# Attention pass of a graph kernel: running maxima by two segmented scans, one rescaled node for four tiles

**Profiler page.** The page is one execution under the profiler, slowest core; times in us unless marked ns, Lnnn a source line. Parts: engine busy times, 40 slices in busy tenths (PEclk is TensorE's granted clock), DMA queues, the critical chain, the costliest instruction groups (busy, mean ns, idle before and its releaser), DMA issues. The chain is left out here.

```text
span 11039.7 us, 154522 instructions
## 1 busy us (share of the span) xinstructions
PE 5751.5 (52%) x31516; PEld 5170.2 (47%) x31517; DVE 8065.8 (73%) x27541; ACT 3043.4 (28%) x8454; POOL 6759.1 (61%) x6962
## 2 busy tenths in 40 slices
PE   4445444447878777778744344444435444444441
PEld 4344434446767776767634333333334333333331
DVE  3787777779989999989856666666666666666666
ACT  0344344435555555555500111111110000000000
POOL 1777777765555555555500777777770577777772
PEclk7666666668888888888855555555556555555555
DMA  5787777862222222222300222222231122222223
GB/s 114 209 233 229 229 226 231 233 179 76 76 76 75 76 75 75 76 75 75 73 31 14 53 53 52 53 53 53 53 50 22 44 53 53 53 53 53 53 53 39
DMA packets 825585, 1007.06 MB, mean 91 GB/s; under 512 B 386393, under 2 KB 653237, under 8 KB 825464
## 3 DMA queue, kind: packets, MB, share of 16 engines
q0 software_dynamic: 276992, 682.58, 24.5%
q1 hardware_dynamic: 548471, 323.05, 10.1%
HBM read 754.65 MB, written 250.49 MB: 91 GB/s over the span
## 5 line engine op out<-in xcount | busy, mean ns | idle before, releaser
L1409 POOL DMA_INDIRECT c_g<-ltab,c_rec x3520 | 3343.1, 950 | 1981.1 <-issue 980.2
L1442 PE MATMUL c_psA<-c_g,c_hot 128*128 128x128 f32 x7040 | 1822.4, 440 | 2672.7 <-DVE c_hot L1487 2672.7
L1442 PEld LDWEIGHTS c_psA<-c_g,c_hot 128*128 128x128 f32 x7040 | 1567.5, 328 | 2927.6 <-DVE acc L1484 2860.1
L926 POOL DMA_INDIRECT a_g<-kvtab,a_row x1760 | 1736.4, 987 | 1359.4 <-ACT a_row L934 880.7
L517 POOL DMA_INDIRECT acc<-kvtab,ks x1664 | 1673.6, 1006 | 507.0 <-issue 501.5
L1462 DVE SCALAR_TENSOR_TENSOR c_junk<-iota,c_rec,regA 128x128 f32<-128x128 f32 x3520 | 1031.2, 349 | 1041.5 <-DMA c_g<-ltab,c_rec 1041.3
L1484 DVE TENSOR_TENSOR acc<-acc,c_psA 128x128 f32 x3520 | 994.5, 283 | 544.4 <-issue 505.0
L1417 ACT COPY c_rec<-records 128x8 f32 (+1 forms) x880 | 173.0, 197 | 3966.8 <-DVE c_hot L1487 3954.7
L1487 DVE TENSOR_SCALAR c_hot<-iota,c_rec,c_gate 128x128 f32<-128x128 f32 x3520 | 1226.9, 350 | 0.0
L949 ACT ACTIVATE a_sc<-a_miss,a_score 128x128 f32<-128x128 f32 x3520 | 1075.4, 389 | 29.7 <-DVE a_score L1044 13.1
L1104 DVE SCALAR_TENSOR_TENSOR acc<-acc,a_ex,a_psA 128x65 f32 x3520 | 829.9, 280 | 158.3 <-issue 140.5
(11 more groups left out here) (210 smaller groups left out, 9720.6 us busy)
## 6 DMA issues: line engine op xcount, KB each, us to landing
kvtab<-acc SPq DMA_DIRECT2D x416, 512.0 KB
c_g<-ltab,c_rec POOLq DMA_INDIRECT x3520
e_rec<-in_edge_attr SPq DMA_DIRECT2D x103, 512.0 KB
a_g<-kvtab,a_row POOLq DMA_INDIRECT x1760
acc<-kvtab,ks POOLq DMA_INDIRECT x1664
ltab<-s_trow SPq DMA_DIRECT2D x28, 451.5 KB
kvtab<-n_kv SPq DMA_DIRECT2D x14, 899.5 KB, 4.9
out<-x_res SPq DMA_DIRECT2D x1, 6208.0 KB
```

What stands on the lines that cost most here:

```text
L926: nc.gpsimd.indirect_dma_start(out=g[r][:, j, :], out_offset=None, in_=kvtab2, in_offset=bass.IndirectOffsetOnAxis(row[r][:, j:j + 1].bitc ...
L1409: nc.gpsimd.indirect_dma_start(out=g[r][:, j, :], out_offset=None, in_=ltab, in_offset=bass.IndirectOffsetOnAxis(rec[r][:, j, 0:1].bitcast ...
L1442: m = nc.tensor.matmul(psA[r][:, j * D:(j + 1) * D], hot[r % 2][:, j, :], g[r][:, j, 0:D], start=True, stop=True)
```

**Timings so far.**

- time before, median of 3 (lowest, highest): 11037.65 us (11034.19, 11041.47)
- the profiled execution: time, span: 11041.49 us, 11039.7 us
- PE, PEld busy: 5751.5 us (52%), 5170.2 us (47%)
- DVE (VectorE) busy: 8065.8 us (73%)
- ACT (ScalarE) busy: 3043.4 us (28%)
- POOL (GpSimd) busy: 6759.1 us (61%)

**Task.**

```python
    q = q_all[dst].reshape(-1, HEADS, CH)
    k = k_all[src].reshape(-1, HEADS, CH)
    v = v_all[src].reshape(-1, HEADS, CH)
    e = (edge_attr @ We).reshape(-1, HEADS, CH)
    k = k + e
    alpha = jnp.sum(q * k, axis=-1) / math.sqrt(CH)
    m = jax.ops.segment_max(alpha, dst, num_segments=N)
    ex = jnp.exp(alpha - m[dst])
    denom = jax.ops.segment_sum(ex, dst, num_segments=N)
    a = ex / (denom[dst] + 1e-16)
    out_e = (v + e) * a[:, :, None]
    out = jax.ops.segment_sum(out_e.reshape(-1, HEADS * CH), dst, num_segments=N)
```

**Change tried.** In the first pass, after the sort by destination, VectorE compares each sorted edge's node with that of the edge before it (shifted by one through DRAM) and stores a vector `breaks` in DRAM, -1e30 where a new node begins and 0 elsewhere. Four units are added to the sort's list of units.

In the attention pass the masked 128 x 128 score matrices, their eight transposes, the reduction over 1,024 columns and the running maxima per node go. In their place the 128 x 2 scores of each tile are turned to 2 x 128, one scan over 2 x 512 elements takes the prefix maximum that starts anew at each break, and a second scan runs over it backwards, so that each edge has the maximum of its node's run within the turn. Five small matrix products turn the maxima back, with the factor for the one node that may continue from the turn before. That factor reaches `acc` by two columns added to the first tile's sum (`VW` is 132); only the first tile's two heads are rescaled, the other three tiles are added 130 columns at a time. Each turn loads its 513 breaks by a DMA. Gathered rows and one-hot tiles have eight buffers in place of four, some PSUM tiles two in place of one, and the stagger is four turns. The core of the diff (GpSimd's gathers and the value rows' product on VectorE stay as they were but for the buffers):

```diff
+                act.wait_ge(unit_done, vector_units[u + 1])
+                act.dma_start(nodes[1:1 + P * SLOTS].rearrange("(p c) -> p c", c=SLOTS), node_now).then_inc(marked, 16)
+                act.dma_start(nodes[0:1].rearrange("(o c) -> o c", o=1), c["half_pi"][0:1, 0:1]).then_inc(marked, 16)
+                act.wait_ge(marked, 32)
+                act.dma_start(node_before, nodes[0:P * SLOTS].rearrange("(p c) -> p c", c=SLOTS)).then_inc(before_in, 16)
...
+                act.wait_ge(unit_done, vector_units[u + 1])
+                act.dma_start(breaks.rearrange("(p c) -> p c", c=SLOTS), node_now).then_inc(breaks_stored, 16)
...
+        def mark(u):
+            bits, other = Xi[stage_of[u] % 2], Xi[(stage_of[u] + 1) % 2]
+            us.then(nc.vector.tensor_scalar(other, bits, 18, None, ALU.arith_shift_right))
+            us.then(nc.vector.tensor_scalar(eid, bits, SLOTS * P - 1, None, ALU.bitwise_and))
+            us.then(nc.vector.tensor_scalar(eid, eid, float(P * COLS), float(1 << 14), ALU.is_ge, ALU.mult))
+            return nc.vector.tensor_tensor(node_now, other, eid, ALU.add)
+        def find_breaks(u):
+            dve.wait_ge(before_in, 16)
+            us.then(nc.vector.tensor_tensor(node_now, node_now, node_before, ALU.not_equal))
+            return nc.vector.tensor_scalar(node_now, node_now, NEG, None, ALU.mult)
...
+            if is_loop(q) or q >= 2:
+                sp.wait_ge(scanned, q - 1)
+            sp.dma_start(cut[r % 2][:], breaks[bass.ds(q * RUN, RUN + 1)].rearrange("(o d) -> o d", o=1).broadcast_to([HEADS, RUN + 1])).then_inc(cut_in[r % 2], 16)
...
-        def masked(q, r):
-            act.wait_ge(score_ready, q + 1)
-            act.wait_ge(miss_ready, q + 1)
-            wait_used(act, sc_turned, q)
-            for j in range(4):
-                for h in range(HEADS):
...
+        def alphas(q, r):
+            act.wait_ge(sum_ready, q + 1)
+            nc.scalar.activation(alpha[r % 2][:], psA[:, HEADS * HW:VW], ACT.Copy, bias=1.0, scale=1.0).then_inc(alpha_ready, 1)
...
+        def weights(q, r):
+            w = wv[r % 2]
+            act.wait_ge(dd_ready, q + 1)
+            used(act, sum_ready, q - 1)
+            nc.scalar.activation(faded[r % 2][:], fade_slot, ACT.Exp)
+            nc.scalar.activation(w[:, :, 0:HEADS * HW].rearrange("p t (h w) -> p t h w", h=HEADS)[:, :, :, CH], dd[r % 2][:], ACT.Exp).then_inc(ex_ready, 1)
+            act.wait_ge(ex_ready, q + 1)
+            nc.scalar.activation(w[0:1, 0, HEADS * HW:VW], faded[r % 2][:], ACT.Copy, bias=-1.0, scale=1.0).then_inc(faded_ready, 1)
...
+        def turn_scores(q, r):
+            pe.wait_ge(score_ready, q + 1)
+            used(pe, scanned, q)
+            for j in range(4):
+                m = nc.tensor.transpose(psS[0:HEADS, j * P:(j + 1) * P], score[r % 4][:, j, :], c["ident"][:])
+            m.then_inc(score_turned, 1)
...
+        def turn_back(q, r):
+            pe.wait_ge(scanned, q + 1)
+            used(pe, dd_ready, q)
+            used(pe, ex_ready, q)
+            for j in range(4):
+                nc.tensor.matmul(m_slot[:, j, :], top_[r % 2][:, j * P:(j + 1) * P], c["ident"][0:HEADS, 0:HEADS], start=True, stop=True)
+            nc.tensor.matmul(fade_slot, fade[r % 2][:], c["ident"][0:HEADS, 0:HEADS], start=True, stop=True).then_inc(m_ready, 1)
...
+            for j in range(4):
+                n = VW if j == 0 else HEADS * HW
+                m = nc.tensor.matmul(sums(j), hot[r][:, j, :], wv[r % 2][:, j, 0:n], start=True, stop=True)
+            m.then_inc(sum_ready, 1)
...
-                wait_used(pe, mx_ready, q)
-                for j in range(4):
-                    m = nc.tensor.matmul(psM[:, 2 * j:2 * j + 2], hotT[p][:, j * P:(j + 1) * P], mx[p % 2][:, j + 1, :], start=True, stop=True)
-                m.then_inc(m_ready, 1)
-            if live(q + 1):
-                query(q + 1, (r + 1) % 4)
...
-                for j in range(4):
-                    for h in range(HEADS):
-                        m = nc.tensor.transpose(psX[:, (2 * j + h) * P:(2 * j + h + 1) * P], sc[:, j, h, :], c["ident"][:])
-                m.then_inc(sc_turned, 1)
-            if live(q + 2):
...
-        def maxima(q, r):
-            m_ = mx[r % 2]
-            dve.wait_ge(mx_step, 6 * q + 2)
-            dve.wait_ge(sc_turned, q + 1)
-            nc.vector.tensor_reduce(tmax[:].rearrange("p t h -> p (t h)"), psX[:].rearrange("p (t d) -> p t d", d=P), AX.X, ALU.max).then_inc(tmax_ready, 1)
-            dve.wait_ge(tmax_ready, q + 1)
-            for h in range(HEADS):
-                m = nc.vector.tensor_tensor_scan(m_[:, 1:5, h], penq[r][:], tmax[:, :, h], m_[:, 0, h:h + 1], ALU.add, ALU.max)
-            m.then_inc(mx_ready, 1)
...
+        def maxima(q, r, twos):
+            now, last = prefix[r % 2], prefix[(r + 1) % 2]
+            dve.wait_ge(cut_in[r % 2], 16 * twos + 16)
+            dve.wait_ge(score_turned, q + 1)
+            used(dve, m_ready, q - 1)
+            nc.vector.tensor_tensor_scan(now[:], cut[r % 2][:, 0:RUN], psS[0:HEADS, 0:RUN], last[:, RUN - 1:RUN], ALU.add, ALU.max).then_inc(prefix_ready, 1)
+            dve.wait_ge(prefix_ready, q + 1)
+            nc.vector.tensor_tensor_scan(top_[r % 2][:, RUN - 1::-1], cut[r % 2][:, RUN:0:-1], now[:, RUN - 1::-1], NEG, ALU.add, ALU.max).then_inc(top_ready, 1)
+            dve.wait_ge(top_ready, q + 1)
+            nc.vector.scalar_tensor_tensor(fade[r % 2][:], cut[r % 2][:, 0:1], last[:, RUN - 1:RUN], top_[r % 2][:, 0:1], ALU.add, ALU.subtract).then_inc(scanned, 1)
...
+        def differences(q, r):
+            dve.wait_ge(m_ready, q + 1)
+            used(dve, ex_ready, q - 1)
+            nc.vector.tensor_tensor(dd[r % 2][:], score[r % 4][:], m_slot, ALU.subtract).then_inc(dd_ready, 1)
...
         def weigh(q, r):
+            w = wv[r % 2][:, :, 0:HEADS * HW].rearrange("p t (h w) -> p t h w", h=HEADS)
             dve.wait_ge(ex_ready, q + 1)
-            e = ex[r % 2][:, 0, :, :]
-            nc.vector.tensor_tensor(wv[r % 2][:, :, :, 0:CH], g[r][:, :, D:KE].rearrange("p t (h d) -> p t h d", h=HEADS),
-                                    e.unsqueeze(3).broadcast_to([P, 4, HEADS, CH]), ALU.mult)
...
-        def add(q, r, bs, n):
-            j, h = n // HEADS, n % HEADS
-            dve.wait_ge(added, 8 * q + max(n, 1))
-            at = acc[:, bass.ds(bs[j], 1), h * HW:(h + 1) * HW].rearrange("p o w -> p (o w)")
-            nc.vector.scalar_tensor_tensor(at, at, ex[r % 2][:, 1, j, h:h + 1], sums(j)[:, h * HW:(h + 1) * HW],
-                                           ALU.mult, ALU.add).then_inc(added, 1)
+        def add(q, r, bs):
+            dve.wait_ge(alpha_ready, q + 1)
+            for n in range(5):
+                j = max(0, n - 1)
+                dve.wait_ge(added, 5 * q + 1 + n)
+                if n < HEADS:
+                    at = acc[:, bass.ds(bs[0], 1), n * HW:(n + 1) * HW].rearrange("p o w -> p (o w)")
+                    m = nc.vector.scalar_tensor_tensor(at, at, alpha[r % 2][:, n:n + 1], sums(0)[:, n * HW:(n + 1) * HW], ALU.mult, ALU.add)
+                else:
+                    at = acc[:, bass.ds(bs[j], 1), :].rearrange("p o w -> p (o w)")
+                    m = nc.vector.tensor_tensor(at, at, sums(j), ALU.add)
+                m.then_inc(added, 1)
...
         def body(q, r, k):
+            if live(q - 3):
+                bs = buckets(q - 3)
+            if live(q - 1):
+                p = q - 1
+                maxima(p, (r - 1) % 8, p // 2 if isinstance(p, int) else 4 * k + (r - 1) // 2)
+            if live(q - 2):
+                differences(q - 2, (r - 2) % 8)
             if live(q):
                 scores(q, r, k)
-            if live(q - 1):
-                penalties(q - 1, (r - 1) % 4)
-            if live(q):
-                summed_scores(q, r)
-            if live(q - 1):
-                maxima(q - 1, (r - 1) % 4)
...
-                dve.wait_ge(sum_ready, q - 1)
-            for n in range(8):
-                if live(q - 2):
-                    add(q - 2, (r - 2) % 4, bs, n)
-                if live(q - 1) and n >= 5:
-                    exponents(q - 1, (r - 1) % 4, n - 5)
-            if live(q - 1):
-                exponents(q - 1, (r - 1) % 4, 3)
-                exponents(q - 1, (r - 1) % 4, 4)
-            if live(q + 2):
-                one_hot(q + 2, (r + 2) % 4)
-            if live(q - 1):
-                weigh(q - 1, (r - 1) % 4)
-        nc.vector.memset(acc[:], 0.0).then_inc(acc_zeroed, 1)
...
-        cp.then(nc.vector.tensor_scalar(pen[:], pen[:], NEG, None, ALU.mult))
-        dve.sem_inc(pen_ready, 1)
+                weigh(q - 2, (r - 2) % 8)
+            if live(q - 3):
+                add(q - 3, (r - 3) % 8, bs)
+            if live(q + 3):
+                one_hot(q + 3, (r + 3) % 8)
+        for w in wv:
```

(216 more changed lines are left out.)

52 lines of the change are left out of this document (9 added, 43 removed).

**Predicted.** VectorE was taken to bound the attention pass: turn 6.94 to about 7.0 us (+0.25 less 0 to 0.3), +30 us in 440 turns, plus about 15 us in the first pass, giving 11,080 us, range 10,880 to 11,230.

**After the run.** Change in run time: +1.6%.

The kernel after takes 11218.17 us (median of 4, 11217.75 to 11221.38) beside 11037.62 us of the kernel before (median of 4, 11034.19 to 11041.47): ratio 1.0165, 95% interval 1.0148 to 1.0181. It is slower by 181 us.

What follows compares the result with a forecast made beforehand.

Steps and rivals of the forecast that it cites:

- the forecast's own sum, +0.25 us a turn: VectorE's attention turn: 4.45 us of new work for 4.2 us removed, +0.25, before subtracting 0 to 0.3 for register loads.
- That VectorE bounds the pass: Attention pass: VectorE, busy 451 of 500 us, sets the pass by its own instruction sequence, times 440 turns.
- The scan at 2.1 ns per element: Two dependent 512-element scans on VectorE each turn: 1.29 + 1.25 us, with gaps 2.6; plain column rate 1.05 ns.
- The five additions at 1.55 us: VectorE's attention turn: five additions that wait for one another, 5 x 0.31 = 1.55 us.
- Register loads that may hide, 0 to 0.3 us: VectorE's attention turn: register loads may hide under the one-hot pass, taking 0 to 0.3 us off.
- First pass, +15 us: First pass: six passes over 2,048 elements and the DRAM round trip add about 15 us.
- TensorE's clock may fall, and its slack carries it: Attention pass: TensorE's 24 products become 21; its clock may fall from 0.87, which its slack should carry.
- The other side, a scan at the plain rate, 5.9 us a turn and 10,620 us: Rival for VectorE's scans: 0.7 us each, turn 5.9 us, time about 10,620 us; faster given chance 0.34.

**Why the prediction was right.**

The outcome and its main cause: the kernel after is slower, 11218.17 us against 11037.62 (ratio 1.0165), because VectorE's program order sets each of the 440 turns of the attention pass, and the change gives VectorE 7.35 us of it a turn where it had 6.94. The two segmented scans are what it pays: 1265 and 1211 ns over 512 elements each, with their gaps and the fade 2.68 us, where the reduction over 1,024 columns and the two small scans took 1.61. With plain elementwise instructions on the same operands in their place the kernel took 0.9805 of the time before, so the carry alone (532 ns per scan) is worth 0.036 of the time, more than the whole loss of 0.0165. The forecast was +42 us; the measured loss is 181, 12 us inside the range's upper end. The mechanism was foreseen, but the sign hung on little and was in part luck: the forecast's own sum, +0.25 us a turn less 0 to 0.3 for register loads, reaches zero, and the one term that it had clearly wrong, the additions at 158 us too little, is most of the loss and pushed the time the forecast way.

- **That VectorE bounds the pass.** Right. It is busy 448 of 500 us after (451 before), and its whole turn shows no wait for another engine. Four transposes more on TensorE in each turn cost only 36 us.
- **The scan at 2.1 ns per element**, taken between bounds from the four-element scan (13 ns above the fixed part, 3 ns each) and the plain column's 1.05 ns. Right, if the fixed part is that of the plain instruction, which only the four-element scan suggests: the extra is 532/512 = 1.04 ns, so 2.08 ns per element. The rows of the kernel before left anything from 1.05 to 3 ns open, and the forecast gave no working for 2.1 between them. The two scans and their gaps were put at 2.6 us and took 2.55. "DVE: opcode table, instruction layouts, handler registers and perf-mode slots" of the Trainium skill, under "Datapath and trigger behaviour", says that the scan runs at half throughput; the trace agrees, 2.08 ns against 1.05.
- **The five additions at 1.55 us.** This term was mis-sized: they took 1.91. The forecast used the 0.03 us that separates two dependent instructions at fixed addresses. Before an addition whose place comes from a register and which waits for the one before, the gap is 0.142 us. With the additions at a fixed place, which also took away the register loads, the gap was 0.034 us, the five took 1.49 us, and the kernel took 0.9965 of the time before. So the additions with the small differences took 1.99 us against 2.05, a saving of 0.06 where the forecast's terms make about 0.4. The 0.36 us too few make 440 x 0.36 = 158 us, more than the 138 us by which the time lies above the forecast of 11,080 us, and the first pass below gives some of it back. With eight additions that overlap by head again they took 1.68 us and the kernel 1.0082 of the time before.
- **Register loads that may hide, 0 to 0.3 us.** In most turns they hid in full, behind the one-hot pass (0.34 us of idle before, none after), but they came back as 0.52 us at the end of each loop body of eight turns, 0.065 us a turn. The forecast's arithmetic is a little off here: 0.25 less the middle of 0 to 0.3 is 0.10 us a turn, 44 us and not 30.
- **First pass, +15 us.** Wrong in that it does not show: the six new instructions last 1.2 to 2.3 us each, 9.7 us in sum, and the attention pass's `memset` of `acc` starts at 2424.0 us before and between 2419.8 and 2424.2 us in the five kernels that have the new instructions. VectorE is busy 792 of 1,000 us in that pass, which leaves them room; what hid them was not tried.
- **TensorE's clock may fall, and its slack carries it.** Right: it fell from 0.87 to 0.72, and TensorE, though it is busy 396 of 500 us (before 387), ended no wait of VectorE between 3500 and 5000 us.
- **The other side, a scan at the plain rate, 5.9 us a turn and 10,620 us.** With plain instructions in place of the scans the turn was 6.44 us and the time 10,815 us. The direction was right and the size too good: the additions' 0.36 us stay, and VectorE begins to wait for the scores that TensorE turns, 0.08 us a turn.

In sum the forecast turn of 7.0 us was 0.35 too short, and the additions alone make 0.36 us; what else was off cancels.

**What to carry to other kernels.**

Count a chain of dependent instructions with its gaps, and take the gaps from a pair of the same kind: behind a wait, an instruction with an address from a register cost 0.14 us of idle here, one with a fixed address 0.03. A segmented scan over few partitions replaces much ScalarE and TensorE work, but where VectorE is the bound its price here was the number of elements along the free axis times twice the plain rate, though it filled two partitions only: one scan over 2 x 512 scores (1265 or 1211 ns) cost as much as a reduction over 128 x 1,024 (1215 ns). Work taken from engines with slack (here 1,117 us of ScalarE's) bought nothing.

**What the runs showed of the hardware.**

- A `tensor_tensor_scan` of 512 fp32 elements on two partitions takes 1211 to 1267 ns on the mean of a run, read forwards from PSUM or backwards from SBUF; an elementwise instruction of the same operands 679 to 733 ns.
- Two dependent VectorE additions stand 0.142 us apart with places from registers, 0.034 us with fixed places (both from the end of the one to the start of the next, both behind a semaphore wait); no run tells whether register instructions behind the wait or the addition itself take the difference. Where each waits for the last but one instead, additions of 65 columns with places from registers start 0.21 us apart, in the kernel before and in the kernel after with its additions cut by head again.
- TensorE's busy share hardly moved while its work did: 387 us of 500 at a granted clock of 0.87 (before), 396 at 0.72 (after), 398 at 0.79 (four transposes more a turn). The means lie between the two levels of 1.2 and 2.4 GHz (0.5 and 1.0). The same query product lasts 315 ns before, 356 after, and 332 with the four transposes more: here more work came with faster products, less work with slower ones. Why the clock followed in this way was not tried.
